# Score tiles interleaved per query in SBUF, and context chunks packed one block per load in DRAM

**Profiler page.** The page is one execution under the profiler, slowest core; times in us unless marked ns, Lnnn a source line. Parts: engine busy times, 40 slices in busy tenths (PEclk is TensorE's granted clock), DMA queues, the critical chain, the costliest instruction groups (busy, mean ns, idle before and its releaser), DMA issues. The chain is left out here.

```text
span 359.3 us, 7333 instructions; the slowest of 8 cores (356.5 to 359.3 us)
## 1 busy us (share of the span) xinstructions
PE 339.8 (95%) x2854; PEld 231.7 (65%) x2854; DVE 272.5 (76%) x528; ACT 176.7 (49%) x344; POOL 208.7 (58%) x205
## 2 busy tenths in 40 slices
PE   5799998999999999999999999998899989999884
PEld 4476676678678768768868867854466444444543
DVE  4674479997699697599969769769835678888962
ACT  3564262942681671592563474260715955545510
POOL 1032330899589779679769769969300355555630
PEclk9699999999999999999999999999999999999999
DMA  6993402900001710120597050069999999992000
GB/s 143 331 296 88 157 2 66 286 1 2 3 0 60 240 55 2 16 102 3 172 319 270 2 198 37 2 171 299 364 328 358 334 353 341 344 345 86 1 2 15
DMA packets 10415, 55.61 MB, mean 155 GB/s; under 512 B 1294, under 2 KB 3278, under 8 KB 7310
## 3 DMA queue, kind: packets, MB, share of 16 engines
q1 hardware_dynamic: 10382, 55.15, 46.6%
HBM read 55.01 MB, written 0.13 MB: 153 GB/s over the span
## 5 line engine op out<-in xcount | busy, mean ns | idle before, releaser
L925 DVE SCALAR_TENSOR_TENSOR S<-pS,rk,mask 128x256 f32<-128x256 f32 x104 | 45.1, 478 | 27.0 <-PE pS L469 23.3
L345 POOL TENSOR_TENSOR p_l<-S,p_h 128x1792 f16<-128x1792 f32 (+2 forms) x15 | 48.5, 3235 | 23.4 <-ACT p_h L793 23.4
L469 PE MATMUL pF<-w_h,context 128*128 128x256 f16 (+1 forms) x288 | 52.3, 280 | 0.5 <-DVE w_l L874 0.5
L1087 POOL TENSOR_TENSOR keys<-keys 128x400 f16<-128x400 f32 (+1 forms) x32 | 30.7, 958 | 24.9 <-ACT keys L754 24.9
L934 DVE TENSOR_REDUCE mx<-S 128x256 f32<-128x3328 f32 x7 | 41.8, 5970 | 0.0
L469 PE MATMUL pS<-qh,keys 128*128 128x256 f16 x208 | 40.7, 273 | 0.4 <-DVE S L925 0.3
L469 PE MATMUL pF<-w_l,context 128*128 128x256 f16 (+1 forms) x144 | 40.4, 281 | 0.0
L469 PE MATMUL pF<-context,w_h 128*128 128x400 f16 (+1 forms) x160 | 40.2, 332 | 0.0
L787 ACT ACTIVATE S<-S,lnb 128x1792 f32<-128x1792 f32 (+3 forms) x18 | 27.4, 1527 | 18.9 <-DVE S L956 18.9
L956 DVE TENSOR_TENSOR S<-S,pO 128x1792 f32<-128x1792 f32 (+3 forms) x18 | 30.1, 1688 | 8.4 <-PE pO L556 8.4
L469 PEld LDWEIGHTS pF<-w_h,context 128*128 128x128 f16 (+1 forms) x288 | 29.4, 102 | 4.8 <-DVE w_l L874 1.2
(11 more groups left out here) (279 smaller groups left out, 779.0 us busy)
## 6 DMA issues: line engine op xcount, KB each, us to landing
wq_st<-wq_dram SPq DMA_DIRECT2D x8, 1024.0 KB, 8.8
win<-win_dram SPq DMA_DIRECT2D x2, 2560.0 KB, 22.1
context<-win_dram SPq DMA_DIRECT2D x2, 2560.0 KB, 19.7
keys<-win_dram SPq DMA_DIRECT2D x2, 2560.0 KB, 25.0
w_st<-wkv_dram SPq DMA_DIRECT2D x6, 512.0 KB, 5.4
wq_st<-wout_dram SPq DMA_DIRECT2D x3, 1024.0 KB, 16.4
values<-win_dram SPq DMA_DIRECT2D x1, 2560.0 KB, 20.6
m_win<-win_dram SPq DMA_DIRECT2D x1, 2560.0 KB, 24.4
```

Source lines behind the costliest of these rows:

```text
L345: eng.tensor_tensor(p_l[:, t0:t1, :], S[:, s % 2, t0:t1, :], p_h[:, t0:t1, :], ALU.subtract).then_inc(done, 1)
L469: mm = pe.matmul(out, u, v, start=first and j == 0, stop=final and j == 2)
L925: ins = dve.scalar_tensor_tensor(out=S[:, s % 2, t, :].rearrange("p (r q) -> p r q", r=REP), in0=bank[:, t % 2, :].rearrange("p (r q) -> p ...
L1087: pool.tensor_tensor(sq_l[:, c0:c0 + w], sq_f[:, c0:c0 + w], sq_h[:, c0:c0 + w], ALU.subtract).then_inc(sql_ok, 1)
```

**Starting point.**

| | before |
|---|---|
| median time (3 runs, 359.84 to 360.3) | 360.04 us |
| profiled execution: its time / span of its slowest core | 360.72 / 359.3 us |
| busy, share of the span: PE / DVE / ACT / POOL | 95% / 76% / 49% / 58% |
| maximum over the tiles (L934): first and last start of the 7 | 51.1 and 218.0 us |
| exponential (L787) and high copy (L793): median of one | 1587 and 1497 ns |
| L940 and L945, the maximum of the last stage | 5570 and 426 ns, at 244.3 and 250.3 us |
| context loads (L397), median time to landing over the 8 | 8.2 us |
| PE idle before its matmuls on a DVE context split (L865) | 4.0 us in 4 waits |

**Computes.**

```python
x = x + xattn(layernorm(x), ctx)          # 32 query heads, 8 key/value heads, head size 128
x = x + state_space(layernorm(x))         # 64 heads, 8 groups
x = x + experts(layernorm(x))             # top-1 of 8, rank 16

def xattn(h, ctx):                        # float32
    q, k, v = h @ Wq.T, ctx @ Wk.T, ctx @ Wv.T
    q, k = rmsnorm(q, qw), rmsnorm(k, kw)
    scores = q @ k.T / sqrt(128) + mask   # each key head serves 4 query heads
    return (softmax(scores) @ v) @ Wo.T
```

**Modification.**

`S` keeps its size, its two slots and its tile program, but within a slot the order is query column first and key tile second: neighbouring tiles of one column are 4 bytes apart, and neighbouring columns of one tile are 13 x 4 = 52 bytes apart (before: 1024 bytes and 4 bytes). The instructions that read or write `S`, their order, shapes and waits are the same; only their addresses step differently. The context staging is still laid over the flat tile. In DRAM the context of each of the 8 loads is now one contiguous block of 128 rows; before, each partition's row held all the chunks one after the other.

```diff
-        S = sb("S", [P, 2, KT, QC], F32)
+        S_flat = sb("S", [P, 2 * KT * QC], F32)[:, :]
+        S = S_flat.rearrange("p (a q t) -> p a t q", a=2, t=KT)
...
-        S_flat = S[:, :, :, :].rearrange("p a t q -> p (a t q)")
...
-                run = slice(KC * c0 + rows.start * w, KC * c0 + rows.stop * w)
-                sp.dma_start(ctx_st[i][:, rows, :].rearrange("p k c -> p (k c)"), ctx_t[:, run]).then_inc(ctx_in[n], 16)
+                run = slice(P * (KC * c0 + rows.start * w), P * (KC * c0 + rows.stop * w))
+                sp.dma_start(ctx_st[i][:, rows, :].rearrange("p k c -> p (k c)"),
+                             ctx_t[run].rearrange("(p c) -> p c", p=P)).then_inc(ctx_in[n], 16)
...
-        return np.concatenate([rows_first(context[c0:c0 + w].T, KC).reshape(P, KC * w) for c0, w in CH], axis=1)
+        return np.concatenate([rows_first(context[CH[i][0]:CH[i][0] + CH[i][1]].T, KC)[:, rows].reshape(-1) for i, rows in CTX_JOBS])
```

More of the change, by code:

```diff
@@ L1817, with context_jobs @@
     shared = {n: np.ascontiguousarray(v) for n, v in shared.items()}
-    def context_chunks(context):
-        return np.concatenate([rows_first(context[c0:c0 + w].T, KC).reshape(P, KC * w) for c0, w in CH], axis=1)
-    per_core = [{"x": np.ascontiguousarray(a["x"][c]), "ctx_t": np.ascontiguousarray(context_chunks(a["ctx_4096"][c]))} for c in range(CORES)]
+    def context_jobs(context):
+        return np.concatenate([rows_first(context[CH[i][0]:CH[i][0] + CH[i][1]].T, KC)[:, rows].reshape(-1) for i, rows in CTX_JOBS])
+    per_core = [{"x": np.ascontiguousarray(a["x"][c]), "ctx_t": np.ascontiguousarray(context_jobs(a["ctx_4096"][c]))} for c in range(CORES)]
     nc = bacc.Bacc("TRN2", target_bir_lowering=False, num_devices=CORES, dynamic_dma_scratch_size=1024)
```

**Estimate beforehand.** TensorE was taken as the bound in the attention stages, so only its waits count: 360 us before, plus 13 over seven stages, plus 3 for the last stage, gives 376 us, range 356 to 396.

**After the run.** Slower: a run takes 12.7% more time than it did.

The kernel with the change takes 406.96 us (median of 10 runs) against 360.02 us before in the same comparison: ratio 1.1273, 95% interval 1.1232 to 1.1314, so 47 us slower. The profiled execution took 407.08 us, with a span of 405.6 us on its slowest core (core 7).

A forecast was written before the change was run, and what follows sets the result against it.

The forecast's parts named there:

- The gain of the maximum: VectorE's maximum over the scores: at unit step it should save 3328 x 0.65 = 2.2 us a stage.
- The single estimate of 0.65 ns more per element: Every access of the scores except the maximum, now stepping by 52 bytes, was taken to cost 0.65 ns more per element.
- ScalarE's passes: The two ScalarE passes over the scores in each stage: 4.3 us more per stage.
- the length of a stage: Attention stages: a chain 4.3 us longer against 2.5 us slack gives about 1.9 us waiting each, 13 us over seven.
- The slack: Between a remainder's end at 104.14 and TensorE's read of it at 106.63 in one stage: 2.5 us.
- GpSimd's room: GpSimd in the stages: from 20.6 us in a stage of 27.8 to 25 to 27, just below the stage.
- The rise: GpSimd's added work per stage: 2.2 us for the remainder and 2.2 to 4.3 for the additions.
- The ends: Last stage, where nothing overlaps: some 5 us more for its chain less 2 for the maximum; loads under 1 us.
- The way to a faster kernel: Scores: a 52-byte step costs nothing, only 1024 was slow; about 357 us; chance 0.2 for faster by over 0.2%.
- Its other half: Stages in that case: VectorE saves 2.2 us each behind a full TensorE; only last maximum and first loads shorten the end.
- The block loads: Context loads, now one contiguous DRAM block each: they change by under 1 us.

**Why the prediction was wrong.**

The main cause of the 47 us: every pass over the scores except the maximum now steps by 52 bytes, and the large ones take 1.3 to 2.0 times as long; ScalarE's exponential and copy and GpSimd's remainder and additions together, with only their steps changed in the old kernel, raise it from 360.69 to about 399 us (398.5 and 399.24 in two runs). With unit steps in subtract, exponential, copy, remainder and additions, and the new order for eviction and maximum alone, the cores span 355.1 to 357.4 us against 356.5 to 359.3 before: the loss is gone. About 4 of the 47 us go with a lower TensorE clock on some cores; the two executions without it took 402.85 and 403.14 us.

- The direction was right: slower, because the one pass that gains, the maximum, is paid for by all others. Forecast 376 us in a range of 356 to 396, measured 406.96.
- The gain of the maximum was sized well: 2.2 us a stage forecast, 5970 - 3610 ns = 2.4 measured.
- The single estimate of 0.65 ns more per element did not fit all engines. Measured per element: exponential 1.03 to 2.01 ns, copy 0.97 to 1.90, subtract 1.14 to 1.91, eviction 1.87 to 2.57, remainder 2.02 to 2.54, the largest addition 2.24 to 3.75. ScalarE's passes were mis-sized: 4.3 us a stage forecast, (1443 + 1373) ns x 18 / 8 = 6.3 measured.
- The step that failed is the length of a stage, "about 1.9 us" more (4.3 less 2.5 is 1.8): the four passes of one part were taken as a chain that ends at TensorE's read of that part, where all beyond a slack of 2.5 us would become waiting. The slack was misread. The remainder that ended at 104.14 us was that of a stage's second part, and at 106.63 TensorE began on the first part; it came to the second one behind the transposes of the maxima, 5.0 us after its remainder:

```profile
108.92 0.38 PE L550 MATMUL pO<-ident,mx 128*128 128x128 f32 x2
109.14 0.27 PE L469 MATMUL pO<-p_h,values 128*128 128x256 f16 x1
```

With 5.0 us of slack 4.3 us would have cost nothing on this path, and with the change TensorE does not wait on it in any stage but the last. On core 0 it waits for VectorE's evictions of values and scores and for GpSimd's sums instead (us in total, times, longest):

```profile
PE pF L470 <- DVE values L893: 9.3, 2, 5.1
PE pS L470 <- DVE S L926: 7.9, 7, 3.2
PE pO L605 <- POOL psum_hl L365: 7.3, 5, 2.6
```

The stage grew by 5.3 us on core 0 and 6.1 on the slowest core.

- What runs in its place is a closed loop: GpSimd's reciprocal root releases the evictions, these lead over maximum, subtract, exponential and copy to GpSimd's remainder, and behind remainder and additions, in program order, comes the reciprocal root again, two stages later. With the change VectorE waits 16.5 us on core 0 and 7.5 on the slowest core for that root before its evictions (3.4 before). The loop is read from the waits; no run cuts it.
- GpSimd's room was misread too: 20.6 us of work in a stage of 27.8 were taken, and 25 to 27 with the change. From maximum to maximum on core 0 its work in stages 2 to 6 was 22.2 to 24.1 us before and 27.2 to 31.1 with the change, in stages that lasted 28.2 to 29.5 before. The rise was forecast well (4.4 to 6.5 us; measured 0.83 us x 2.1 for the remainders and some 3.9 us for the additions), but hardly any room was left, the less as the engine must also wait inside the stage: with the change it idles 39.8 us before its remainders for ScalarE's copies (23.4 before).
- A term that the forecast did not have is VectorE's weight splits in two of the stages: beside a GpSimd addition two of them took 8.75 and 9.62 us instead of 4.1, VectorE's evictions of values came late by that and by the longer subtract, and TensorE waited 4.2 and 5.1 us for them. On core 0 these two stages grew by 8.0 us each in the mean, the three without such splits by 3.5. What goes beyond the sum of the parts lies here too. GpSimd's steps alone lengthen a stage without splits by 1.3 us, ScalarE's alone by 1.6, both together by 2.7, which is no more than their sum; in the two with splits it is 1.3, 0.7 and 5.8. No run moves the splits, so their share is read from the timelines. The subtract's steps alone cost 5.4 us of the whole time. What the shares of the whole 47 us are cannot be said more finely than this.
- The ends, where little overlaps, were undersized. For the last stage 3 us net were forecast, and 7.8 measured on the slowest core from the last maximum to the end; with ScalarE's steps alone it is already 5.1 (115.0 to 120.1 us), as four parts pass through ScalarE one behind the other. The first stage, from the first to the second maximum, was counted as any other and grew by 5.3 us on core 0 (23.5 to 28.7), with ScalarE's steps alone by as much.
- The way to a faster kernel, a step of 52 bytes that costs nothing, is refuted by the durations above. Its other half, that VectorE's gain hides behind a full TensorE, held: with eviction and maximum alone in the new order, TensorE stays busy 30.00 of 30 us, and the cores' spans are only 1.4 to 1.9 us shorter.
- The block loads were forecast to change under 1 us. With them alone the cores span 356.7 to 358.5 us against 356.5 to 359.3 before, so no change is shown.

The Trainium skill's page "SBUF — State Buffer" (section "Door 1: The DMA port swizzle") states that SBUF has lines of 16 bytes, and that each access which goes to a new line pays. The traces agree: the exponential of 1024 elements took 1150 ns at a step of 4 bytes, 2179 at 16 and 2187 at 52, and that of 768 elements 919 ns at 4, 1344 at 12 and 1742 at 52, so that about half of the price is paid at 12 bytes and all of it from 16 on.

The same page ("SBUF: two separate sides") states that VectorE and GpSimd have one pair of ports between them, and that of a VectorE operation with two SBUF inputs and a GpSimd operation that reads SBUF the one that starts first gets it for the whole instruction. The trace agrees: one weight split, with both inputs in SBUF, took up to 6.13 us instead of 1.22 beside an addition of 5.84 us that had started 0.8 us earlier.

**What to carry to other kernels.**

An order of memory that serves one reader is paid for by every other reader and writer of the tile: count the passes before turning the layout, and take the price per engine, since a stepped float32 pass cost ScalarE twice its time but GpSimd's remainder only a quarter more. When a full TensorE hides the other engines, look for the loop among them, who releases whom from one stage to the next, check which operation a slack is read at, and look for operations of two engines that hold each other up: here most of what went beyond the sum of the parts lay in the two stages where weight splits on VectorE met additions on GpSimd. To speed up one strided reduction, price the other passes first: here it gained 2.4 us a stage, and the others became some 17 us longer (6.3 in ScalarE's passes, 2.6 in the subtract, 13 x 0.18 = 2.4 in the evictions, 5.6 on GpSimd).

**What was not expected of the hardware.**

From 16 bytes on the length of the step did not matter: the exponential takes 3142 ns in the median at 24 to 28 bytes and 3074 at 52, the subtract 2970 and 2968. At 12 bytes an exponential of 768 elements took 1344 ns, between the 919 at 4 bytes and the 1742 at 52. TensorE's granted clock, at its upper level of 2.4 GHz all through the stages before, was 0.78 to 0.81 of that on the slowest core between 68 and 204 us, partly at the lower level of 1.2 GHz, after a stretch from 34 to 68 us in which TensorE had been idle for 3.5 of 34 us. Core 1 was idle for 3.3 us of the same stretch and had 0.95 between 68 and 102 us, so these rows do not show what makes the clock fall. TensorE then looks full (33.93 of 34 us), and yet little would be gained by a faster clock: core 0, at clock 1.00 with 29.50 of 34 us busy, has stages of 33.1 us against 33.9.
